# A decoder layer on eight cores: an eighth expert in halves, and weights loaded and split while the queries are made

## The chip, the cores and the metric

The kernel runs on the 8 cores of one Trainium2 chip, each with its own engines: TensorE (PE in the profile; PEld is its weight load), VectorE (DVE), ScalarE (ACT), GpSimd (POOL) and SyncE (SP), which issues all transfers here. Each core computes two of the 16 sequences, and the cores exchange nothing. The time is the device time of the slowest core in microseconds (us); lower is better.

## What is computed

One pre-norm decoder layer: self-attention with a distance penalty, cross-attention over a context of 722 rows, and a mixture of 16 experts of which each token uses 6.

```python
# x (16, 100, 512), ctx (16, 722, 512); 16 heads of 32; layernorm without weights
x = x + attn(layernorm(x), qkv_w, qkv_b, out_w, out_b, decay_alpha)   # logits - softplus(alpha) * |i - j|
x = x + xattn(layernorm(x), ctx, W_qkv, W_proj, b_proj)               # q from x, k and v from ctx
t = layernorm(x)
probs = softmax(t @ router_w.T + router_b); top 6, renormalised -> gate (tokens, 16)
out = sum over e of (t @ expert_w[e]) * gate[:, e]; out = out / sum(gate) + EPS * sum(top_p)
x = x + out
```

## The kernel before

A core has two batches of T = 100 tokens, 200 columns in all. Every large product is made of float16 pairs: each operand is a high part and a low part, and a product is three products (high x high, high x low, low x high). So each weight arrives in float32 in one of four `raw` buffers (1 MB each) and is split in chunks of 128 x 512: ScalarE writes the high part (`ew_hi`, `wop_hi` ..., `split` in the scalar block), VectorE the low part (`ew_lo` ...). For the context, POOL writes the low part. The list `PIECES` numbers the weights in the order of loading; `load(piece)` on SP waits until the piece four places earlier is split (`is_split`), because it takes over its buffer. `SPLIT_AT` says in which steps of the attention loop the chunks of a piece are split.

The stages in order of time:

1. Up to about 85 us: self-attention, in whose gaps TensorE fills in key and value products of the cross-attention (`fill("F1")` to `fill("F10")`, each emptied by ScalarE and VectorE in `evacuate`), then the queries (`Q_BANKS`, `qx_hi`, `qx_lo`). SP stacks keys and queries into `KS` and `QS` by transfers within the chip (`stack_keys`, `stack_queries`). wo and wp are the two output projections and share the place `wop`.
2. Then the loop over 8 units (4 head groups x 2 batches) of 6 steps (u, c). Per step: scores on TensorE, two exponentials on ScalarE (`P_hi` and the float32 copy `P32`, L828 and L829), their difference on POOL (`P_lo`, L598), weighted values on TensorE three steps later. Beside that VectorE takes maxima of the next unit's scores (`negm`, L1078, one in each of the steps 0 to 3), TensorE does fills, and a piece is split in steps 1, 3, 4, 5 (unit 4: 2 to 5): wp in unit 0, expert e in unit e + 1. `P32`, `P_hi` and `P_lo` are rings of PR = 4.
3. The first batch's tokens are ready in unit 6. The first NH = 7 experts are done in halves: their products on the first batch's 100 columns are fills `("E", e)` in units 6 and 7 and in the tail, ScalarE copies them to `plain`, and POOL multiplies them by the gates and adds them to `acc`. The fills of the tail stand in `tail1` to `tail6`: `X` is the second batch's projection, `T` the transposes of its normalised tokens, `R` the router, `G` the transposed gates, `I` the residual with which `acc` begins. `IDLE_TAIL` puts products in front of `T` and `G` whose result nobody uses (`keep_warm`, L1241).
4. The second batch's halves of those experts follow: TensorE (one bank each, `HALF_BANKS`), VectorE's multiplication by the gates (`tmp`, L975), POOL's addition (L612). Experts 0 and 1 go before `G`, since that waits for VectorE's router chain.
5. The nine experts `FULL` (7 to 15) run on all 200 columns in a ring of four pairs of banks (`EBANKS`): product i + 4 waits for multiplication i. VectorE's order is three pieces split, the seven halves, three pieces, then a piece and a multiplication in turn. The gates reach all partitions through a transfer out and back (`send_gates`: the first part for the NH experts, the second for the others).

A split weight lives in `ew[k % ESLOTS]`, ESLOTS = 7 places. All but one of these lie over something that is used up by then; `split_place_free` waits for that.

## Time and profile before

| | |
|---|---|
| time, median of 3 runs | 254.1 us (252.64 to 257.03) |
| the profiled execution | 253.72 us; span of its slowest core 251.9 us |
| spans of the eight cores | 246.2 to 251.9 us |
| TensorE busy | 223.5 us, 89% of the span |
| VectorE, ScalarE, POOL busy | 175.9, 151.1, 130.2 us |
| one unit of the loop | 10.5 to 11 us; the loop runs from about 90 to 179 us |

The page sums over stages with different limits, so the rows below are taken by stretch. Times are from the start of the span of core 0. A busy TensorE is not one at its peak: matmuls are pipelined and their ends are modelled.

### The profile page before, as it was taken

Reading aid. Unit: us, or ns where it says so; the run is one execution under the profiler, and the core shown is the slowest. Engines: PE = TensorE matmul, PEld = TensorE weight load, DVE = VectorE, ACT = ScalarE, POOL = GpSimd, SP = SyncE. Lnnn points to the kernel's source line nnn. Section 1 sums busy time; section 2 is a strip of 40 time slices with the busy share of each in tenths; the row PEclk is TensorE's granted clock in tenths of the full one; section 3 lists DMA queues with packets and bytes.
Section 4 is the critical chain, followed back from the end, with each engine's and each line's share of the span. In section 5 each row is a group of like instructions: output and inputs, shape, how many; then the busy total and the mean of one; then the engine's idle time right before and its main releaser. Section 6 shows DMA issues by size and latency. Waiting matters only on the chain.

```text
span 251.9 us, 6387 instructions; the slowest of 8 cores (246.2 to 251.9 us)
## 1 busy us (share of the span) xinstructions
PE 223.5 (89%) x2564; PEld 169.4 (67%) x2564; DVE 175.9 (70%) x314; ACT 151.1 (60%) x370; POOL 130.2 (52%) x133
## 2 busy tenths in 40 slices
PE   7576799999999799898998987898899699999994
PEld 3375346564586465675555655787779599999893
DVE  1746699587353467777888786897536894999743
ACT  2746899995472147787977877779524460951000
POOL 5089725621345014655656554567479508309593
PEclk9889999999999999999999997999999999999999
DMA  5999783300996995009927990000396059470001
GB/s 148 272 281 281 298 314 120 117 0 23 130 283 162 125 190 217 0 5 139 275 98 100 172 393 18 0 3 4 50 333 254 1 110 390 164 311 0 3 0 65
DMA packets 11752, 36.83 MB, mean 146 GB/s; under 512 B 5506, under 2 KB 6274, under 8 KB 8778
## 3 DMA queue, kind: packets, MB, share of 16 engines
q1 hardware_dynamic: 11724, 36.44, 52.9%
q8 instruction: 20, 0.33, 0.5%
q14 instruction: 8, 0.07, 0.1%
HBM read 30.96 MB, written 0.42 MB: 125 GB/s over the span
## 4 chain that ended last, share of the span: by engine, by line
PE 35%; DVE 19%; DMA 16%; ACT 14%; POOL 6%; issue 6%; SPq 3%; POOLq 1%; DVEq 0%; ACTq 0%
PE psum L1221 24%; DVE ew_lo L862 8%; DMA raw<-ctx 7%; DMA raw<-expert_w 6%; POOL acc L612 4%; ACT P_hi L828 3%; PE psum L1420 3%; DVE negm L1078 3%; ACT ew_hi L645 3%; ACT P L829 2%; DMA QS<-qx_hi 2%; POOL P_lo L598 2%; PE psum L1477 2%; PE psum L1446 1%; ACT probs L721 1%
## 5 line engine op out<-in xcount | busy, mean ns | idle before, releaser
L598 POOL TENSOR_TENSOR P_lo<-P,P_hi 128x400 f16<-128x400 f32 (+1 forms) x48 | 46.1, 961 | 46.1 <-ACT P L829 46.1
L1221 PE MATMUL psum<-nT_hi,ew_hi 128*128 128x100 f16 (+1 forms) x368 | 66.5, 224 | 1.1 <-DVE tmp L975 0.6
L1221 PE MATMUL psum<-nT_hi,ew_lo 128*128 128x100 f16 (+1 forms) x368 | 66.6, 224 | 0.0
L1221 PE MATMUL psum<-nT_lo,ew_hi 128*128 128x100 f16 (+1 forms) x368 | 66.5, 224 | 0.0
L862 DVE SCALAR_TENSOR_TENSOR ew_lo<-raw,ew_hi 128x512 f16<-128x512 f32 x64 | 49.4, 810 | 7.6 <-ACT ew_hi L645 7.5
L645 ACT ACTIVATE ew_hi<-raw 128x512 f16<-128x512 f32 x64 | 37.5, 628 | 15.5 <-DMA raw<-expert_w 10.6
L612 POOL TENSOR_TENSOR acc<-acc,tmp 128x800 f32<-128x800 f32 (+1 forms) x15 | 24.9, 1663 | 24.0 <-DVE tmp L975 22.1
L1221 PEld LDWEIGHTS psum<-nT_hi,ew_hi 128*128 128x128 f16 x368 | 36.0, 98 | 1.6 <-DVE tmp L975 0.8
L1221 PEld LDWEIGHTS psum<-nT_lo,ew_hi 128*128 128x128 f16 x368 | 36.0, 98 | 0.1
L1221 PEld LDWEIGHTS psum<-nT_hi,ew_lo 128*128 128x128 f16 x368 | 36.0, 98 | 0.0
L1078 DVE TENSOR_REDUCE negm<-psum 100x1 f16<-100x722 f32 x32 | 29.1, 908 | 7.6 <-PE psum L1420 7.1
L828 ACT ACTIVATE P_hi<-psum 128x400 f16<-128x400 f32 (+1 forms) x48 | 24.4, 507 | 14.1 <-PE psum L1477 13.6
L829 ACT ACTIVATE P<-psum 128x400 f32<-128x400 f32 (+1 forms) x48 | 24.3, 507 | 0.0
L1420 PE MATMUL psum<-KS,QS 96*100 96x361 f16 x64 | 15.6, 326 | 8.9 <-DVE negm L1078 7.5
L562 POOL TENSOR_TENSOR ctx_lo<-raw,ctx_hi 128x722 f16<-128x722 f32 x8 | 12.3, 1560 | 19.7 <-ACT ctx_hi L645 19.7
L1221 PE MATMUL psum<-ctx_hi,wx_hi 128*128 128x361 f16 x64 | 20.3, 317 | 0.6 <-DVE wx_lo L862 0.6
L1221 PE MATMUL psum<-ctx_hi,wx_lo 128*128 128x361 f16 x64 | 20.3, 317 | 0.0
L1221 PE MATMUL psum<-ctx_lo,wx_hi 128*128 128x361 f16 x64 | 20.2, 316 | 0.0
L1446 PE MATMUL psum<-VA,P_hi 128*128 128x65 f16 (+1 forms) x192 | 17.5, 193 | 1.1 <-POOL P_lo L598 1.0
L1221 PE MATMUL psum<-wx_hi,ctx_hi 128*128 128x512 f16 (+1 forms) x48 | 18.2, 379 | 0.0
L1221 PE MATMUL psum<-wx_lo,ctx_hi 128*128 128x512 f16 (+1 forms) x48 | 18.2, 379 | 0.0
L1221 PE MATMUL psum<-wx_hi,ctx_lo 128*128 128x512 f16 (+1 forms) x48 | 18.2, 379 | 0.0
(158 smaller groups left out, 506.4 us busy)
## 6 DMA issues: line engine op xcount, KB each, us to landing
raw<-expert_w SPq DMA_DIRECT2D x16, 1024.0 KB, 11.8
raw<-xqkv_w SPq DMA_DIRECT2D x3, 1024.0 KB, 8.8
raw<-ctx SPq DMA_DIRECT2D x4, 722.0 KB, 9.4
KS<-k_hi SPq DMA_DIRECT2D x8, 361.0 KB, 7.7
raw<-qkv_w SPq DMA_DIRECT2D x2, 1024.0 KB, 13.9
KS<-k_lo SPq DMA_DIRECT2D x4, 361.0 KB, 10.2
raw<-qkv_w SPq DMA_DIRECT2D x2, 512.0 KB, 7.4
raw<-out_w SPq DMA_DIRECT2D x1, 1024.0 KB, 5.8
```

The lines of the kernel that those rows point to most:

```text
L562: pool.tensor_tensor(lo[:, kd, :], raw_of(piece)[:, kd, :], hi[:, kd, :], ALU.subtract).then_inc(split_lo_pool, 1)
L598: pool.tensor_tensor(P_lo[r][0:m, 0:HB * T], P32[r][0:m, :], P_hi[r][0:m, 0:HB * T], ALU.subtract).then_inc(p_los, 1)
L612: pool.tensor_tensor(a, a, t, ALU.add).then_inc(e_add, 1)
L645: last = act.activation(split_of(piece)[0][:, kd, :], raw_of(piece)[:, kd, :], ACT.Copy, scale=weight_scale(piece))
L828: act.activation(P_hi[r][0:m, 0:HB * T], bank(4 + n % 2, m, HB * T), ACT.Exp, scale=SCALE)
L829: act.activation(P32[r][0:m, :], bank(4 + n % 2, m, HB * T), ACT.Exp, scale=SCALE).then_inc(p_exp, 1)
L862: dve.scalar_tensor_tensor(out=lo[:, kd, :], in0=raw_of(piece)[:, kd, :], scalar=weight_scale(piece), in1=hi[:, kd, :], op0=ALU.mult, op1= ...
L1078: dve.tensor_reduce(negm[:, h:h + 1], psum[0:T, bk:bk + 2, 0:SH], AX.XY, ALU.max, negate=True).then_inc(max_rd, 1)
L1221: mm = pe.matmul(dst, a, b, start=(n == 0), stop=(n == 3 * KD - 1), skip_group_check=parts > 1)
L1420: mm = pe.matmul(bank(max_bank(h) + i, T, SH), QS[0:SROWS, j, f, tokens(b)], KS[u // 2 % 2][0:SROWS, j, u % 2, SH * i:SH * i + SH], start= ...
L1446: pe.matmul(psum[:, 6 + u % 2, o:o + VW], P_hi[r][0:m, q], VA[b][0:m, c, h, :], start=(c == 0 and j == 0), stop=False, skip_group_check=True)
L1477: mm = pe.matmul(psum[0:m, 4 + n % 2, j * T:j * T + T], KS[u // 2 % 2][:, j, u % 2, c * P:c * P + m], QS[:, j, f, tokens(b)], start=True, ...
```

## The change

- **Eight experts in halves.** NH and ESLOTS go from 7 to 8. Experts 0 to 7 are done in halves, 8 to 15 on all columns. `HALF_BANKS` gets an eighth entry, bank 3. In the tail the early half of expert 6 moves in front of the second batch's transposes, expert 7's takes the place behind them, and five keep-warm products stand there in place of ten.
- **The eighth place.** `ew[0]` lies half over the first two of the bias rows (value and output bias of the self-attention), half in room of its own; every other place holds the expert with the next higher number (`ew[i + 1]`). To make room, `P32` has two buffers; the second exponential therefore waits until POOL has used the copy of two steps earlier.
- **Loads.** Expert 0 is loaded before the second half of the second context, and wp before SP waits for the self-attention. In front of the stacked queries SP issues experts 1 and 2 where it issued wp and expert 0.
- **Splits.** Expert 0 is split on ScalarE in front of F7 and on VectorE around F7; wp on both engines around F10. The first part of the context moves in front of F6 on ScalarE. In the loop unit 0 splits nothing; units 1 to 7 split experts 1 to 7.

```diff
-ESLOTS = 7
+ESLOTS = 8
...
-          ("xqkv", 2, KD), ("wo", 0, KD), ("xqkv", 0, KD), ("ctx1", 0, KD // 2), ("ctx1", 1, KD // 2), ("wp", 0, KD)]
-PIECES += [("expert", e, KD) for e in range(E)]
+          ("xqkv", 2, KD), ("wo", 0, KD), ("xqkv", 0, KD), ("ctx1", 0, KD // 2), ("expert", 0, KD), ("ctx1", 1, KD // 2),
+          ("wp", 0, KD)]
+PIECES += [("expert", e, KD) for e in range(1, E)]
...
-NH = 7
+NH = 8
...
-IDLE_TAIL = {"tail4": (("T", 1), 10), "tail6": (("G", 1), 8)}
+IDLE_TAIL = {"tail4": (("T", 1), 5), "tail6": (("G", 1), 8)}
...
-        ("tail1", [("E", 4)]), ("tail2", [("X", 1)]), ("tail3", [("E", 5)]), ("tail4", [("T", 1), ("E", 6)]),
+        ("tail1", [("E", 4)]), ("tail2", [("X", 1)]), ("tail3", [("E", 5), ("E", 6)]), ("tail4", [("T", 1), ("E", 7)]),
...
-for _unit, _piece in enumerate([PIECE["wp", 0]] + [PIECE["expert", e] for e in range(NH)]):
+for _unit, _piece in ((e, PIECE["expert", e]) for e in range(1, NH)):
...
-HALF_BANKS = (2, 3, 4, 5, 6, 7, 2)
+HALF_BANKS = (2, 3, 4, 5, 6, 7, 2, 3)
...
+        ew_hi = at("ew0_hi", [P, KD, D], F16)
+        assert cursor[0] <= rows_place + 2 * D * 4
...
-        P32 = ring("P32", PR, [P, HB * T], F32)
+        P32 = ring("P32", PR // 2, [P, HB * T], F32)
...
             elif name == "expert" and k == 0:
+                eng.wait_ge(v_ev, LB)
+                eng.wait_ge(ln1.bias, LB)
...
-            for piece in range(3, PIECE["ctx1", 1] + 1):
+            for piece in range(3, PIECE["wp", 0] + 1):
...
-            load(PIECE["wp", 0])
-            load(PIECE["expert", 0])
+            load(PIECE["expert", 1])
+            load(PIECE["expert", 2])
...
+            split_piece("ctx1", 0)
             evacuate("F6")
             attended_hi(1)
-            split_piece("ctx1", 0)
+            split_piece("expert", 0)
             evacuate("F7")
...
-                act.activation(P32[r][0:m, :], bank(4 + n % 2, m, HB * T), ACT.Exp, scale=SCALE).then_inc(p_exp, 1)
+                need(act, p_los, n - len(P32) + 1)
+                act.activation(P32[n % len(P32)][0:m, :], bank(4 + n % 2, m, HB * T), ACT.Exp, scale=SCALE).then_inc(p_exp, 1)
...
+            split_half("expert", 0, 0)
             evacuate("F7")
+            split_half("expert", 0, 1)
...
+            split_half("wp", 0, 0)
             evacuate("F10")
+            split_half("wp", 0, 1)
```

SP, from the load of the query weights (`xqkv_w`) to the stacked queries, before:

```order
L450 DMA raw0_92<-xqkv_w 128x2048
L450 DMA raw1_93<-ctx 128x1444
L450 DMA raw2_94<-ctx 128x1444
L485 DMA KS0_134<-ones 1x5776
L485 DMA KS1_135<-ones 1x5776
L480 DMA KS0_134<-k_hi_128 32x4x1444 x2
L480 DMA KS0_134<-k_lo_129 32x4x1444
L450 DMA raw3_95<-xproj_w 128x2048
L450 DMA raw0_92<-expert_w 128x2048
L471 DMA QS_136<-qx_hi_60 32x4x800
```

and of the change (`xproj_w` is wp):

```order
L459 DMA raw0_92<-xqkv_w 128x2048
L459 DMA raw1_93<-ctx 128x1444
L459 DMA raw2_94<-expert_w 128x2048
L459 DMA raw3_95<-ctx 128x1444
L459 DMA raw0_92<-xproj_w 128x2048
L494 DMA KS0_136<-ones 1x5776
L494 DMA KS1_137<-ones 1x5776
L489 DMA KS0_136<-k_hi_130 32x4x1444 x2
L489 DMA KS0_136<-k_lo_131 32x4x1444
L459 DMA raw1_93<-expert_w 128x2048
L459 DMA raw2_94<-expert_w 128x2048
L480 DMA QS_138<-qx_hi_60 32x4x800
```

Expert 0 and wp have moved in front of the keys, and two more experts stand between keys and queries.

ScalarE in unit 0, from step 3 to the first step of unit 1, before (`VA` is a value product's copy):

```order
L828 ACTIVATE P_hi3_144<-psum 128x400
L829 ACTIVATE P323_140<-psum 128x400
L645 ACTIVATE wop_hi_96<-raw3_95 128x512
L805 ACTIVATE QS_136<-psum 1x4x100
L828 ACTIVATE P_hi0_141<-psum 128x400
L829 ACTIVATE P320_137<-psum 128x400
L758 ACTIVATE VA1_133<-psum 128x16x32
L645 ACTIVATE wop_hi_96<-raw3_95 128x512
L828 ACTIVATE P_hi1_142<-psum 82x400
L829 ACTIVATE P321_138<-psum 82x400
L645 ACTIVATE wop_hi_96<-raw3_95 128x512
L828 ACTIVATE P_hi2_143<-psum 128x400
```

and of the change:

```order
L843 ACTIVATE P_hi3_144<-psum 128x400
L845 ACTIVATE P321_140<-psum 128x400
L820 ACTIVATE QS_138<-psum 1x4x100
L843 ACTIVATE P_hi0_141<-psum 128x400
L845 ACTIVATE P320_139<-psum 128x400
L771 ACTIVATE VA1_135<-psum 128x16x32
L843 ACTIVATE P_hi1_142<-psum 82x400
L845 ACTIVATE P321_140<-psum 82x400
L843 ACTIVATE P_hi2_143<-psum 128x400
```

The splits of `wop` are gone from the unit, and `P32` alternates between two buffers.

TensorE in the tail, around the transposes of the second batch (`ident,xn1`), before, from the last products of expert 5's early half to the first of expert 6's:

```order
L1221 MATMUL psum<-nT_hi_56,ew5_hi_103 128x100
L1221 MATMUL psum<-nT_lo_57,ew5_hi_103 128x100
L1221 MATMUL psum<-nT_hi_56,ew5_lo_104 128x100
L1241 MATMUL psum<-wop_hi_96 128x400 x10
L1227 MATMUL psum<-ident_49,xn1_55 128x100 x4
L1221 MATMUL psum<-nT_hi_56,ew6_hi_149 128x100
```

and of the change, from the last products of expert 6's early half to the first of expert 7's:

```order
L1245 MATMUL psum<-nT_hi_56,ew6_hi_105 128x100
L1245 MATMUL psum<-nT_lo_57,ew6_hi_105 128x100
L1245 MATMUL psum<-nT_hi_56,ew6_lo_106 128x100
L1265 MATMUL psum<-wop_hi_96 128x400 x5
L1251 MATMUL psum<-ident_49,xn1_55 128x100 x4
L1245 MATMUL psum<-nT_hi_56,ew7_hi_149 128x100
```

One more early half (48 products) stands in front of the transposes, and five keep-warm products fewer.

## Rows read from the trace of the kernel before

**Rows 1.** The list of cores: span and mean granted TensorE clock.
```profile
core 0: 251.9 us, clock 0.986
```
**Rows 2.** Busy time by stretch: length, then busy us (count) by engine, granted clock, DMA.
```profile
92.00:102.00 10.00, 10.00 (x98) 6.39 (x97) 6.96 (x9) 7.76 (x18) 4.69 (x5) 1.00 0.53 205
...
215.00:235.00 20.00, 20.00 (x236) 19.99 (x233) 20.00 (x27) 9.79 (x18) 7.82 (x4) 1.00 0.35 130
```
**Rows 3.** The chain of waits at the end of unit 0: start, us, what.
```profile
102.66 0.65 ACT wop_hi L645
...
104.27 0.91 DVE negm L1078
```
**Rows 4.** TensorE's timeline there: start, us, instruction, [idle before, releaser].
```profile
105.22 0.51 PE L1420 MATMUL psum<-KS,QS 96*100 96x361 f16 x2 [1.11 <-DVE negm L1078]
```
**Rows 5.** The chain of waits in the query stage.
```profile
79.11 5.51 DMA QS<-qx_hi
```
**Rows 6.** SP's timeline: the load in front of the queries.
```profile
64.20 0.69 SPq L450 DMA_DIRECT2D raw<-expert_w  x1
```
**Rows 7.** Transfers issued from 60 to 78 us: KB each, us to landing.
```profile
raw<-expert_w SPq DMA_DIRECT2D x1, 1024.0 KB, 14.0
...
KS<-k_lo SPq DMA_DIRECT2D x1, 361.0 KB, 10.9
```
**Rows 8.** Busy time by stretch, while keys are stacked; DMA share and GB/s come last.
```profile
66.00:68.00 2.00, 2.00 (x11) 0.91 (x10) 1.61 (x4) 0.29 (x1) 0.00 (x0) 1.00 1.11 124
```
**Rows 9.** VectorE's timeline around the second residual and the first maxima.
```profile
66.01 0.69 DVE L958 SCALAR_TENSOR_TENSOR X<-psum,X 100x512 f32<-100x512 f32 x1 [1.25 <-PE psum L1221]
...
84.02 0.69 DVE L996 SCALAR_TENSOR_TENSOR VA<-psum,VA 82x512 f16<-82x512 f32 x1 [2.19 <-ACT VA L758]
85.21 0.91 DVE L1078 TENSOR_REDUCE negm<-psum 100x1 f16<-100x722 f32 x1 [0.50 <-PE psum L1420]
86.44 0.91 DVE L1078 TENSOR_REDUCE negm<-psum 100x1 f16<-100x722 f32 x1 [0.32 <-PE psum L1420]
```
**Rows 10.** The chain of waits in the tail.
```profile
179.66 2.13 PE psum L1221 x48
...
186.61 1.69 PE psum L1241 x10
...
199.31 0.55 PE psum L1227 x4
```
**Rows 11.** VectorE's timeline in the tail.
```profile
200.37 7.30 DVE L862 SCALAR_TENSOR_TENSOR ew_lo<-raw,ew_hi 128x512 f16<-128x512 f32 x12
207.59 1.08 DVE L975 TENSOR_TENSOR tmp<-psum,gateB 128x400 f32<-128x400 f32 x2
...
214.26 0.57 DVE L975 TENSOR_TENSOR tmp<-psum,gateB 128x400 f32<-128x400 f32 x1 [0.63 <-POOL acc L612]
...
229.89 4.96 DVE L862 SCALAR_TENSOR_TENSOR ew_lo<-raw,ew_hi 128x512 f16<-128x512 f32 x4
...
244.25 0.99 DVE L975 TENSOR_TENSOR tmp<-psum,gateB 128x800 f32<-128x800 f32 x1 [1.38 <-PE psum L1221]
246.31 0.57 DVE L1204 TENSOR_TENSOR tmp<-psum,gateB 128x400 f32<-128x400 f32 x1 [1.07 <-PE psum L1221]
```
**Rows 12.** POOL's timeline at the end.
```profile
235.82 11.99 POOL L612 TENSOR_TENSOR acc<-acc,tmp 128x800 f32<-128x800 f32 x6 [2.74 <-DVE tmp L975]
```
**Rows 13.** The second gates' broadcast: SP's timeline, and landing of its first part.
```profile
200.71 0.99 SPq L506 DMA_DIRECT2D gateB<-gate_scratch  x2
...
gateB<-gate_scratch SPq DMA_DIRECT2D x1, 350.0 KB, 6.7
```
**Rows 14.** TensorE's waits from 178 us on: us in total, times, longest.
```profile
PE psum L1221 <- DVE tmp L975: 0.6, 1, 0.6
```
**Rows 15.** ScalarE's and POOL's timelines in unit 7, steps 0 to 3.
```profile
174.42 0.55 ACT L829 ACTIVATE P<-psum 128x400 f32<-128x400 f32 x1
...
171.43 2.14 POOL L598 TENSOR_TENSOR P_lo<-P,P_hi 128x400 f16<-128x400 f32 x2 [0.62 <-ACT P L829]
```

34 lines of the change are left out of this document (23 added, 11 removed).

## The prediction

> **What bounds the kernel now.** The first view is the list of cores: the profile is of core 0, the slowest, with a span of 251.9 us [rows 1]. Its execution took 253.72 us, so 1.8 us lie outside the span; the sums below are made against 253.72, which is 0.4 us under the median of the three runs (254.1). No change of less than about 2% (5 us) can be told from none by a measurement of this kernel.
>
> The second view is the table by stretch. From 215 to 235 us TensorE and VectorE are both busy for all 20.00 us [rows 2]: the end of the kernel, where the last nine experts run on all 200 columns, has two full engines. In the stretch 92 to 102, the first of the eight cross-attention units, TensorE is busy 10.00 of 10 us [rows 2], since the key and value products of the second batch are dealt into it. So work that is taken off ScalarE and VectorE in the first unit can only be worth something where TensorE stops, and it stops once: at 105.22 it had waited 1.11 us for VectorE's `negm` [rows 4]. The chain of waits says why: `negm` started at 104.27, behind a split of `wop` whose ScalarE half ran at 102.66 for 0.65 us [rows 3]. Every later unit has such a place too, with an expert's split in it.
>
> The third view is the chain in the query stage: nothing runs on the path but the transfer that stacks the queries, `QS`, 5.51 us from 79.11 [rows 5]. The fourth are the timelines of the tail, which carry most of the sum.
>
> **Part 1: the first unit loses its splits.** Units 0 to 7 split wp and experts 0 to 6 before; now units 1 to 7 split experts 1 to 7, and unit 0 none. Each unit from 1 on does the same work as before under another name, so the gain is the one stop: -1.1 us [rows 4]. The bounds: 0, if the next `negm` is late for another reason (TensorE is otherwise full there), and -2.6 if ScalarE's whole share (four of 0.65 us, [rows 3]) came off the path. I take -1.1, since the stop is a row of its own and the rest of the unit is full on TensorE.
>
> **Part 2: the moved splits.** Expert 0 (four on ScalarE, four on VectorE) goes between the value products of the first batch, wp around the last three fills before the maxima. VectorE's four for expert 0 are cut in two by the fill F7 and stand in front of the second residual; both engines wait for TensorE in that stretch, and at most 0.3 us would show. For wp only the second half matters: it stands after the last value evacuation (84.02, 0.69 us) and in front of the first maximum (85.21) [rows 9]. Two splits at 0.61 us (7.30 over twelve, [rows 11]) end at about 85.9 and push that maximum by 0.7 us. Between the maxima VectorE idles 0.32 us each time [rows 9], twice, so nothing is left: 0, with +0.7 as the bound. ScalarE has no work in those us that anyone waits for.
>
> **Part 3: the loads.** SP now issues expert 0 and then the second half of the context and wp before it stacks keys; experts 1 and 2 stand where wp and expert 0 stood, in front of `QS`. The second of those was issued at 64.20 [rows 6] and landed 14.0 us later [rows 7], at 78.2, just before the last of the three parts of `QS` at 79.11 [rows 5]. So `QS` follows directly on the load ahead of it, and each us by which that load is later is a us of the path. The bytes in front of it are the same two megabytes and the keys; but expert 2 waits until expert 0 is split (its last splits stand right before the residual at 66.01 [rows 9], so 1.8 us later), while wp is issued some five us earlier than before, as soon as the query weights are split. The queue is full with the keys at that time (1.11 from 66 to 68, at 124 GB/s) [rows 8], and a full queue hides the later issue; wp's tail holds the keys back a little. I take +0.4 us, bounds 0 and +1.8.
>
> **Part 4: P32 with two buffers.** The second exponential of a step now waits until POOL has subtracted two steps earlier. The tightest place I found is step 3 of unit 7: that exponential started at 174.42 and POOL's second subtraction back ended at 171.43 + 2.14 = 173.57 [rows 15], 0.85 us before, the smallest of the margins that I worked out. So 0; if POOL were a further us late in two steps of each unit it would be 0.15 x 16 = +2.4 us.
>
> **Part 5: the tail.** (a) On TensorE one expert on 200 columns becomes two halves of 100. The late one adds 2.13 us (48 products, [rows 10]); the full one takes away 4.12 us (the two halves of the last expert end 2.06 us apart, 244.25 to 246.31, where VectorE waits for TensorE, [rows 11]). (b) The early half of expert 6 now lies before the transposes of the second batch, in the place of five of the ten keep-warm products (1.69 us for ten, [rows 10]): 2.13 - 0.84 = +1.29 us on the start of the router's chain, which nothing hides, since the gate and all that follows hang on it. Expert 7's early half takes expert 6's old place. The keep-warm products also wait for ScalarE's copy of expert 5's half, which follows its normalisation as before and comes before TensorE gets there, at 186.61 + 2.13 = 188.74, so I add nothing for it. (c) The gates' broadcast: its first part was issued at 200.71 [rows 13] and landed 6.7 us later for 350 KB [rows 13], at 207.4, and VectorE's first multiplication stood at 207.59 [rows 11]: a tie. Now it carries 400 KB, 7.66 us if it goes by size, and it starts 1.29 later: 209.66. The seventh half reuses the bank of the first and waits for that multiplication: TensorE resumes at 201.15 (199.86 before, where the transposes end, [rows 10]), is at the seventh half at 201.15 + 4 x 2.13 = 209.67, and the bank is free at about 210.2: +0.55. (d) TensorE's 0.6 us of waiting for VectorE [rows 14] goes: VectorE has one split less in front of the multiplication that it waited for.
> The sum of the tail: +1.29 + 2.13 - 4.12 + 0.55 - 0.6 = -0.75 us. Bounds: -2.6 without (b) and (c), and -0.16 if VectorE and POOL decide. That is: the first multiplication is 2.07 later, one more half costs 1.2 ([rows 11], 207.59 to 214.26 for seven), one split of four less saves 2.45 and one multiplication of all columns 0.98; the series of six additions on POOL that ended the kernel (235.82, 11.99 us, [rows 12]) then starts 0.16 earlier and ends 0.16 earlier.
>
> A rule is weighed here. The row first: the last expert's four splits took 4.96 us where POOL was adding [rows 11], against 2.43 for four in the series of twelve in which POOL was idle. The Trainium skill, "SBUF — State Buffer", section "Who interferes with whom", says that a VectorE instruction with two inputs in SBUF contends with GpSimd's reads, as a lock for a whole instruction. The split is one; the trace agrees with it. By the row alone the last split would cost what it did; by the rule it would stay long in the new order too, and the moved splits of expert 0 would be long if POOL's context splits lay beside them (these move ahead with ScalarE's).
>
> **The sum.** -1.1 (part 1) + 0 (2) + 0.4 (3) + 0 (4) - 0.75 (5) = -1.45 us: 253.72 - 1.45 = 252.3 us.
>
> **Rivals.**
> *No change, 253.9 us.* VectorE and POOL decide the tail (-0.16), and the stop at 105.22 is filled by another wait, with the loads at +0.4: 253.72 + 0.2. For it: VectorE is full from 215 to 235, and a split beside POOL's additions doubles. Against it: in the last us VectorE waits for TensorE, 1.38 and 1.07 us [rows 11].
> *More, 248.9 us.* The first unit gives ScalarE's whole 2.6 and the tail its -2.6, with +0.4 for the loads: 253.72 - 4.8 = 248.9. For it: after the boundary ScalarE is the chain for some us. Against: TensorE is full in unit 0 and (b) is plain in the order.
> *Slower, 257.3 us.* `QS` is held up by the loads in front of it. A transfer of keys, crowded by two loads, landed 10.9 us after its issue [rows 7], against 5.51 for `QS`: +5.4 in place of +0.4, so 253.72 - 1.85 + 5.4 = 257.3. It decides from a delay of 1.85 us on, where it eats the other two gains. Against: the same bytes lay there before.
>
> **How the numbers follow.** Forecast 0.46, its own range 251.2 to 253.3; no change 0.27; more 0.14; slower 0.10; another wait, P32's among them, 0.03. The time is the likeliest case's, 252.3. The range 249.8 to 255.0 reaches from the forecast's own towards both sides and leaves out somewhat over half of "more" and of "slower". Faster by over 2% (under 249.0) needs all of "more": 0.05. Slower by over 2% (over 259.2): 0.03. Within: 0.92.
>
> **What would show it.** TensorE's stop of 1.1 us for `negm` at the end of unit 0 is gone, and unit 0 is about 1 us shorter, units 1 to 7 as long as before. `QS` lands within 0.5 us of 84.6. The transposes of the second batch start about 1.3 us later against the end of the last unit; TensorE waits some 0.5 us before the seventh half; from its resumption to its last product it takes 46.1 us (6 x 2.13 + 0.55 + 8 x 4.12), not 48.3. The prediction is wrong if the second exponentials wait for POOL, if `QS` lands after 86.5, or if TensorE waits for VectorE by more than 1 us in the last eight experts.

## The result and the profile after

The changed kernel takes 256.78 us (median of 4 executions, 254.22 to 257.78), the kernel before on the same chip 253.37 (251.22 to 257.03). The ratio is 1.0124, its 95% interval 1.0073 to 1.0175: slower, by less than 2%. (The prediction held that under 2% nothing could be told from no change; with these intervals half a per cent can.) The forecast was 252.3 us, its range 249.8 to 255.0: the time is outside, and it went the other way.

The ratios in this document leave out executions in which a die ran at a lower clock or which took over 1.5% more than the kernel's fastest; since some kernels here spread widely, the median of all executions stands beside the ratio.

The list of cores of the kernel after answers most of the question. It goes with [rows 1], where core 0 was the slowest:

```profile
core 0: 246.3 us, clock 0.985
core 1: 254.8 us, clock 0.973
core 2: 245.1 us, clock 0.993
core 3: 252.5 us, clock 0.978
core 4: 252.4 us, clock 0.980
core 5: 247.1 us, clock 0.985
core 6: 245.4 us, clock 0.986
core 7: 254.0 us, clock 0.963
```

Four cores are at 245 to 247 us, which the kernel before reached only on its fastest one (246.2 to 251.9), and four at 252 to 255. Below, an undisturbed core is one like those first four: its queries come in time, and TensorE hardly stops in its tail, which is the stretch from the maxima of the eighth unit to the last addition. Over four executions after and seven before (those of the group a below), the fastest core took 246.5 us before and 245.7 after in the mean, the slowest 252.2 before and 254.6 after. So there are two things to read: why an undisturbed core gained, and what holds up the others.

**The gain is there.** ScalarE writes the maxima of a unit into `QS` once per unit, so the distance of these rows is the length of a unit. ScalarE's timeline of the kernel after, core 0, these rows alone:

```profile
87.73 0.50 ACT L820 ACTIVATE QS<-psum 1x400 f16<-1x400 f32 x1
96.77 0.50 ACT L820 ACTIVATE QS<-psum 1x400 f16<-1x400 f32 x1 [1.20 <-PE psum L1453]
106.64 0.50 ACT L820 ACTIVATE QS<-psum 1x400 f16<-1x400 f32 x1 [0.62 <-PE psum L1453]
```

and the same of the kernel before:

```profile
90.36 0.50 ACT L805 ACTIVATE QS<-psum 1x400 f16<-1x400 f32 x1
99.58 0.50 ACT L805 ACTIVATE QS<-psum 1x400 f16<-1x400 f32 x1 [0.85 <-PE psum L1429]
110.45 0.50 ACT L805 ACTIVATE QS<-psum 1x400 f16<-1x400 f32 x1 [0.31 <-PE psum L1429]
```

The first two distances on core 0 are 9.04 and 9.87 us after, 9.22 and 10.87 before: 1.18 us less. It is the same on all eight cores; the next three units keep their length (10.8, 10.5, 10.8 in both).

**First loss: the queries on three cores.** The chain of waits of the kernel after, core 1, where [rows 5] had 5.51:

```profile
77.65 9.86 DMA QS<-qx_hi
...
87.55 0.84 PE psum L1444 x2
88.39 1.81 PE psum L1245 x6
```

and the table by stretch there (length, busy us by engine, then granted clock, DMA share, GB/s):

```profile
86.00:88.00 2.00, 0.45 (x2) 0.36 (x3) 0.00 (x0) 0.00 (x0) 0.00 (x0) 0.50 1.06 127
...
92.00:94.00 2.00, 2.00 (x13) 1.30 (x11) 0.94 (x2) 0.48 (x1) 0.00 (x0) 0.83 1.01 392
```

`QS` takes 4.3 us longer than in [rows 5], and TensorE, which had idled, goes on at a granted clock of 0.50 (1.2 of 2.4 GHz) for some 6 us. From the last issue of `QS` to the first scores it takes 9.9 us on core 1, 8.2 on core 7, 6.9 on core 3, 5.5 to 5.7 on the others; before it was 5.5 to 5.7 on all eight. The loads in front are why. The transfers issued from 60 to 70 us, core 1 (KB each, median us to landing):

```profile
raw<-expert_w SPq DMA_DIRECT2D x2, 1024.0 KB, 16.9
```

It is 12.1 on core 0, 15.7 on core 7, 14.9 on core 3; the load of expert 0 that stood there took 13.5 to 14.0 on all cores. Cores 1 and 7 are the two slowest, and their tails are undisturbed (80.8 and 81.1 us): in this execution the late queries set the time.

**Second loss: the tail, on core 4 above all.** The gates are first written to memory (`gate_scratch`) and then broadcast to all partitions (`gateB`) in two parts, the first for the halves. SP's timeline of the kernel before, core 0, up to [rows 13]:

```profile
199.35 0.32 SPq L501 DMA_DIRECT2D gate_scratch<-gateT  x1
```

and of the kernel after, core 4:

```profile
198.15 0.32 SPq L510 DMA_DIRECT2D gate_scratch<-gateT  x1
201.20 1.00 SPq L515 DMA_DIRECT2D gateB<-gate_scratch  x2
202.25 6.52 SPq L459 DMA_DIRECT2D raw<-expert_w  x3
```

its transfers from 190 to 215 us, and the first part of the broadcast alone (issued from 201.15 to 201.25):

```profile
gateB<-gate_scratch SPq DMA_DIRECT2D x2, 400.0 KB, 9.9
gate_scratch<-gateT SPq DMA_DIRECT2D x1, 6.2 KB, 3.0
```

```profile
gateB<-gate_scratch SPq DMA_DIRECT2D x1, 400.0 KB, 7.7
```

VectorE's timeline, the first multiplications of the halves [rows 11]:

```profile
208.95 1.06 DVE L995 TENSOR_TENSOR tmp<-psum,gateB 128x400 f32<-128x400 f32 x2 [2.11 <-PE psum L1245]
```

and TensorE's, where it waits:

```profile
209.58 0.22 PE L1245 MATMUL psum<-nT_hi,ew_hi 128*128 128x100 f16 x1 [0.86 <-DVE tmp L995]
...
214.56 0.20 PE L1245 MATMUL psum<-nT_hi,ew_hi 128*128 128x100 f16 x1 [1.76 <-issue]
```

Three things happen. The gates' 6.2 KB write is done 3.0 us after its issue (3.0 to 4.3 on all cores; 1.35 to 1.38 before, the distance of SP's two issues). The first part of the broadcast lands 7.7 us after its issue (9.9 is the middle of both parts), at 208.9, and VectorE waits 2.11 us for it (the row names TensorE, whose first late half was long done). On the other cores that part took 4.2 to 6.3 us, for the same 400 KB. And TensorE waits 0.86 us for the seventh half's bank (the place in PSUM that the first half's result leaves when VectorE has multiplied it) and then stops for 1.76 us in the middle of the eighth half, with no releaser at all. The tail takes 85.5 us on core 4, 82.7 on core 3, 80.6 to 81.1 on the others (81.0 to 82.8 before).

### The profile page after: what moved, and what is told of

It reads as the page before. It is cut to its first block, busy times and chain, and to the rows that moved or that the text cites. A ratio compares the mean times of both kernels' runs of the same rounds, so it can differ in the third digit from the quotient of the medians.

```text
span 254.8 us, 6478 instructions; the slowest of 8 cores (245.1 to 254.8 us)
## 1 busy us (share of the span) xinstructions
PE 225.0 (88%) x2607; PEld 170.0 (67%) x2607; DVE 172.4 (68%) x314; ACT 151.7 (60%) x371; POOL 130.9 (51%) x135
## 4 chain that ended last, share of the span: by engine, by line
PE 49%; DVE 14%; ACT 13%; DMA 13%; issue 5%; SPq 3%; POOL 2%; ACTq 0%; DVEq 0%; POOLq 0%
PE psum L1245 39%; DMA raw<-ctx 6%; DMA QS<-qx_hi 4%; PE psum L1444 3%; DVE ew_lo L878 3%; DVE negm L1102 3%; ACT P_hi L843 3%; ACT P L845 2%; ACT ew_hi L654 2%; POOL P_lo L607 2%; DMA gate_scratch<-gateT 2%; PE psum L1501 2%; PE psum L1470 1%; ACT probs L734 1%; PE psum L1265 1%
## 5 line engine op out<-in xcount | busy, mean ns | idle before, releaser
L878 DVE SCALAR_TENSOR_TENSOR ew_lo<-raw,ew_hi 128x512 f16<-128x512 f32 x64 | 47.2, 775 | 8.5 <-ACT ew_hi L654 8.4
L1102 DVE TENSOR_REDUCE negm<-psum 100x1 f16<-100x722 f32 x32 | 29.1, 908 | 14.9 <-PE psum L1444 14.6
L1245 PEld LDWEIGHTS psum<-nT_hi,ew_hi 128*128 128x128 f16 x384 | 37.6, 98 | 1.2 <-DVE gateT L1033 0.6
L1245 PEld LDWEIGHTS psum<-nT_lo,ew_hi 128*128 128x128 f16 x384 | 37.6, 98 | 0.1
L1245 PEld LDWEIGHTS psum<-nT_hi,ew_lo 128*128 128x128 f16 x384 | 37.5, 98 | 0.0
L621 POOL TENSOR_TENSOR acc<-acc,tmp 128x400 f32<-128x400 f32 (+1 forms) x15 | 23.8, 1588 | 23.4 <-DVE tmp L995 21.5
L1444 PE MATMUL psum<-KS,QS 96*100 96x361 f16 x64 | 16.4, 339 | 12.7 <-DVE negm L1102 6.4
L571 POOL TENSOR_TENSOR ctx_lo<-raw,ctx_hi 128x722 f16<-128x722 f32 x8 | 12.3, 1562 | 18.1 <-ACT ctx_hi L654 18.1
L1245 PE MATMUL psum<-ctx_hi,wx_hi 128*128 128x361 f16 x64 | 21.1, 329 | 0.6 <-DVE wx_lo L878 0.6
L1245 PE MATMUL psum<-ctx_hi,wx_lo 128*128 128x361 f16 x64 | 21.1, 329 | 0.0
L1245 PE MATMUL psum<-ctx_lo,wx_hi 128*128 128x361 f16 x64 | 21.0, 328 | 0.0
L995 DVE TENSOR_TENSOR tmp<-psum,gateB 128x400 f32<-128x400 f32 (+1 forms) x15 | 11.4, 766 | 10.7 <-POOL acc L621 8.0
## 6 DMA issues: line engine op xcount, KB each, us to landing
raw<-qkv_w SPq DMA_DIRECT2D x2, 1024.0 KB, 11.6
```

Source lines behind the costliest of these rows:

```text
L571: pool.tensor_tensor(lo[:, kd, :], raw_of(piece)[:, kd, :], hi[:, kd, :], ALU.subtract).then_inc(split_lo_pool, 1)
L621: pool.tensor_tensor(a, a, t, ALU.add).then_inc(e_add, 1)
L878: dve.scalar_tensor_tensor(out=lo[:, kd, :], in0=raw_of(piece)[:, kd, :], scalar=weight_scale(piece), in1=hi[:, kd, :], op0=ALU.mult, op1= ...
L995: return dve.tensor_tensor(t, src, g, ALU.mult)
L1102: dve.tensor_reduce(negm[:, h:h + 1], psum[0:T, bk:bk + 2, 0:SH], AX.XY, ALU.max, negate=True).then_inc(max_rd, 1)
L1245: mm = pe.matmul(dst, a, b, start=(n == 0), stop=(n == 3 * KD - 1), skip_group_check=parts > 1)
```

## The experiments

Medians are of all executions (in brackets their number, and how many of them the ratio uses), ratios against the kernel before on the same chip. The rows beginning with a, with c, d, e and f ran on five different chips (b_loads_behind with a, b_fetch with c), on which the kernel before had medians of 254.05, 254.24, 253.46, 254.54 and 254.48: across these groups compare ratios, not times.

| kernel | median us | ratio [95%] |
|---|---|---|
| a_loads_behind | 256.77 (4, 4) | 1.0098 [1.0025, 1.0171] |
| a_qs_on_act | 259.05 (4, 3) | 1.0175 [1.0090, 1.0260] |
| b_loads_behind | 255.14 (4, 4) | 1.0039 [0.9961, 1.0117] |
| a_behind_tail | 255.82 (4, 3) | 1.0040 [0.9954, 1.0127] |
| c_shift | 255.11 (10, 8) | 1.0035 [0.9993, 1.0077] |
| c_parts | 254.74 (10, 7) | 1.0009 [0.9963, 1.0056] |
| b_fetch | 256.08 (10, 9) | 1.0062 [1.0022, 1.0103] |
| c_best | 255.60 (10, 6) | 0.9999 [0.9946, 1.0051] |
| d_gates | 254.16 (12, 10) | 1.0014 [0.9978, 1.0050] |
| d_after_gates | 255.06 (12, 7) | 1.0014 [0.9973, 1.0055] |
| d_gates_shift | 251.92 (12, 11) | 0.9965 [0.9933, 0.9997] |
| d_before_gates | 253.04 (12, 11) | 0.9965 [0.9935, 0.9996] |
| e_hold | 249.68 (7, 4) | 0.9811 [0.9750, 0.9871] |
| e_shift_only | 257.37 (6, 4) | 1.0104 [1.0035, 1.0174] |
| e_behind_shift | 256.03 (12, 6) | 1.0017 [0.9969, 1.0066] |
| e_gates_shift | 253.68 (12, 11) | 0.9987 [0.9941, 1.0032] |
| f_after_hold | 259.11 (12, 4) | 0.9931 [0.9874, 0.9988] |
| f_before_hold | 253.56 (12, 9) | 0.9978 [0.9935, 1.0022] |

What the tail showed in their profiles, as ranges over the eight cores: from the issue of the gates' write to that of the broadcast; landing of the broadcast (mean of its parts); the second packet of TensorE's code from the gates' write on, counted from that write (queue q8 in windows of half a microsecond; the first comes on the write or within 4 us of it); the longest stop of TensorE without a releaser; and the tail.

| kernel | write | broadcast | code | stop | tail |
|---|---|---|---|---|---|
| before | 1.4 | 5.1 to 9.7 | 10.5 to 15 | 1.0 | 81.0 to 82.8 |
| after | 3.0 to 4.3 | 5.5 to 9.9 | 7.5 to 13.5 | 1.8 | 80.6 to 85.5 |
| a_loads_behind | 2.9 to 3.5 | 5.5 to 10.2 | 7.5 to 14.5 | 3.1 | 79.7 to 87.9 |
| c_shift | 1.4 to 1.7 | 5.3 to 9.0 | 9.5 to 14 | 3.4 | 79.1 to 86.4 |
| e_shift_only | 1.4 | 5.7 to 10.3 | 8.5 to 16 | 3.9 | 79.1 to 87.6 |
| d_gates | 2.9 to 4.9 | 4.7 to 7.7 | 9 to 12.5 | 2.3 | 80.4 to 84.8 |
| d_gates_shift | 1.4 | 5.2 to 7.4 | 9 to 12.5 | 2.7 | 79.1 to 83.7 |
| f_after_hold | 2.9 to 3.6 | 4.9 to 5.9 | 7 to 9.5 | none | 79.9 to 82.7 |
| e_hold | 1.4 | 4.4 to 5.9 | 7 to 8 | none | 79.1 to 79.6 |

### The queries

a_loads_behind:

```diff
-            load(PIECE["expert", 1])
-            load(PIECE["expert", 2])
             sp.wait_ge(q_lo, KD)
             stack_queries()
+            load(PIECE["expert", 1])
             stack_keys(1)
+            load(PIECE["expert", 2])
```

> The change, with one edit: the loads of experts 1 and 2 stand behind the stacking of the queries (QS) and no longer in front of it. Queue theory: QS lands late on cores 1, 3 and 7 of the changed kernel (first scores 6.9 to 9.9 us after its last issue, 5.5 to 5.7 on the other five and on all cores of the kernel before) because it stands in SP's queue behind two loads that landed slowly there. Then all eight cores show 5.5 to 5.8 us here, no core loses TensorE's clock at 86 to 92 us, the slowest core falls to what cores 3 and 4 take for their tails (about 250 to 250.5 us to the last addition), and the time is 252 us or less, under the kernel before. Contention theory (the loads slow QS by their traffic, and so do those of the other cores): QS still takes over 6.5 us on some core, and the time stays near 256. Tail theory (the slowest core is made by the gates' late broadcast alone): QS may be mended, the time stays at 254 to 256.

`QS` took 5.25 to 5.45 us on all eight cores, as the queue theory has it, and the time hardly moved: 256.77 us, ratio 1.0098. So the late queries come from the place of these loads, and the tail alone is enough for the loss. The tail is even clearer here. TensorE's timeline on core 7:

```profile
208.22 0.22 PE L1245 MATMUL psum<-nT_hi,ew_hi 128*128 128x100 f16 x1 [2.35 <-DVE tmp L995]
...
214.53 0.24 PE L1245 MATMUL psum<-nT_hi,ew_hi 128*128 128x100 f16 x1 [3.09 <-issue]
```

The second stop begins 69 recorded products behind the first product of the seventh half, that is in the eighth half, whose bank had long been free. On core 3 of this kernel and on core 4 of the kernel after it begins at the same 69th product: a place in the program, not an event. The DMA queues in the window 211.25 to 211.50 us on core 7:

```profile
q1 hardware_dynamic: 9, 0.04, 46.3%
q8 instruction: 1, 0.02, 43.0%
```

A packet of instructions is under way just when TensorE stops; 43% of 16 engines' quarter microsecond is 1.7 us on one engine. It ends at 213.0, and TensorE goes on 1.5 us later. It is so in all 20 kernels: of 51 stops without a releaser (0.4 us and more, behind the gates' write) 50 end 1.2 to 1.6 us behind the end of a packet of q8, and the other 0.9. The clock then adds to it (stretches of the same core):

```profile
214.00:216.00 2.00, 1.47 (x19) 1.46 (x19) 0.57 (x1) 0.00 (x0) 1.66 (x3) 0.64 0.96 315
216.00:218.00 2.00, 2.00 (x20) 1.90 (x18) 1.02 (x2) 1.39 (x3) 0.84 (x2) 0.51 0.93 393
```

b_loads_behind is the same edit in the kernel before:

> The kernel before, with the same edit: its loads in front of QS (wp and expert 0) stand behind it. Since QS took 5.5 to 5.7 us there on all eight cores, queue theory gives no gain: 253 to 254.5 us, and slower if the later wp (its first chunk is split in step 1 of unit 0) holds up the first unit. If it falls by over 2 us, QS was held up in the kernel before as well, in executions that the profile does not show.

255.14 us against 254.05: no gain, as expected.

a_qs_on_act issues `QS` from ScalarE's queue, with the loads left where they are:

```diff
+            act.wait_ge(q_lo, KD)
+            for r, part in enumerate((qx_hi, qx_lo, qx_hi)):
+                act.dma_start(QS[HD * r:HD * r + HD, :, :, :], part[:]).then_inc(qs_ld, 16)
             split_half("wp", 0, 0)
```

> The change, with one edit: QS is issued from ScalarE's own DMA queue, in front of its first two splits of wp; the loads of experts 1 and 2 stay where they are on SP, so their traffic is the same and only the place in a queue is gone. Queue theory: QS takes 5.5 to 6.5 us on every core even where loads are in flight, and the time is 252 to 253 us. Contention theory: on the cores whose loads are in flight at that time QS takes 7 to 10 us as before, and the time stays near 256.

`QS` took 5.86 to 6.03 us on every core, while the loads still took 12.0 to 15.5: it was the place in the queue, and the other traffic costs it half a microsecond at most. The time forecast was wrong, since the edit has a cost that I had left out. The chain of waits on core 0:

```profile
77.61 0.63 ACTq L806
...
85.02 1.20 DVE wop_lo L874 x2
86.22 0.29 DVE negm L1098
```

The three issues occupy ScalarE for 2 us, the splits of wp behind them come later, and VectorE's share of them (the row `wop_lo`) now stands on the path in front of the first maxima, which come 6.9 us after the first scores and not 5.7.

### The order in the tail

a_behind_tail adds to a_loads_behind, with the unused products moved as the expectation says (the lines of that are left out here):

```diff
-        ("tail4", [("T", 1), ("E", 7)]), ("tail5", [("R", 1)])
+        ("tail4", [("T", 1)]), ("tail5", [("R", 1), ("E", 7)])
```

> The change with the loads behind QS as in the first kernel, and another order in the tail: the early half of expert 7 stands behind the second batch's router product, and no longer in front of it; two unused products in front of the transposes in place of five, six in front of the router product. The step (b) of the prediction says that what stands in front of the transposes and of the router delays the gates' chain one for one: the gates' write should then start about 1 to 1.5 us sooner after the last unit than in the first kernel, the broadcast land as much sooner, and TensorE not wait before the seventh half on any core; 1 to 1.5 us under the first kernel, so about 250 us. If VectorE and POOL decide the end it is the same as the first kernel within 0.5 us.

The tails are 79.9 to 80.9 us on four cores, as on the undisturbed ones of a_loads_behind, and 84.8 to 86.3 on the others: no gain from the order. But the gates were not written sooner (32.9 us after the eighth maxima on core 0, 32.2 in a_loads_behind): VectorE had them ready 0.6 us earlier, and TensorE came to their transposes 2.2 us after that, since the moved half and the eight unused products now stood in front of them. So this run does not test whether an earlier start would help.

### Where TensorE's code is loaded

c_shift is a_loads_behind with `IDLE_PRODUCTS` (unused products at four places in unit 5) 0 in place of 5 and none in front of the transposes; only unused products go.

> As a_loads_behind (the change with the loads of experts 1 and 2 behind QS), but 25 products fewer of those that nobody uses: none of the 4 x 5 in unit 5, none of the five in front of the second batch's transposes. The work that counts is the same; TensorE's instructions only stand some 50 places earlier in its program. Code theory: the packets of queue q8 load TensorE's instructions at fixed places of its program; in the change one of them falls on the gates' write (0.5 to 1 us behind its issue; the write then takes 3.0 to 3.5 us in place of 1.36), and the one after it falls among the broadcast and the loads (at 7.5 to 10 us, on the slow cores at 13.5 to 14), where TensorE runs out of instructions for 3 us. Here the first packet should come at 1.6 to 2.5 us as in the kernel before, the write take 1.4 to 2 us, the stall of 2.5 to 3 us in the middle of the eighth half be gone or under 1.2 us on every core, and the time fall by 2 to 4 us, to 253 to 254.5. Size theory (the first part of the broadcast is larger by 50 KB and that is what holds TensorE): write and stalls as in a_loads_behind, time 256 to 257.

The write took 1.36 to 1.39 us on seven cores and 1.66 on one, so that part holds. The stops did not go (2.4 and 3.4 us on cores 0 and 4), so the other half of the code theory fell: the next packet was late on these two (13.2 and 14.2 us, 9.6 to 11.2 on the others), though the first packet came behind the write as foreseen. A slow broadcast alone does not make it late: core 7 had the slowest, 9.0 us, and its packet at 9.8. And the cores lost 1 to 2.2 us in the last unit (12.5 to 13.7 us in place of 11.5 on seven of them), with mean granted clocks of 0.951 to 0.978: the products in unit 5 had been worth something.

b_fetch puts 40 tiny unused products at the start of the kernel before:

```diff
-WARM_UP = 20
+WARM_UP = 16
             keep_warm(WARM_UP_BANK, qx_hi, WARM_UP)
+            for _ in range(40):
+                pe.matmul(psum[0:1, WARM_UP_BANK, 0:1], qx_hi[:, 0, 0:1], qx_hi[:, 0, 0:1], start=True, stop=True)
```

> The kernel before, with 16 in place of 20 warming products at the very start and 40 products of one column behind them, whose results nobody uses; nothing else is touched, and TensorE idles there. Its program from the first transposes on stands 36 products (about 72 instructions) later. Code theory: the packet that came 2.0 to 3.5 us behind the issue of the gates' write now comes about 1.5 us sooner, at 0 to 1.5 us; the write takes about 3 us in place of 1.36 on all cores, TensorE runs dry by 1 to 3 us in the late halves or the first full experts on the cores with a slow broadcast, and the kernel is slower by 2 to 3 us (256 to 257). Size theory, or any other that does not rest on where the code stands: 253.5 to 254.5 as before.

It is 0.62% slower (interval 0.22 to 1.03). SP's timeline on core 1:

```profile
195.59 0.33 SPq L501 DMA_DIRECT2D gate_scratch<-gateT  x1
199.17 0.98 SPq L506 DMA_DIRECT2D gateB<-gate_scratch  x2
```

The write took 2.95 to 4.2 us on six cores, 1.35 and 1.40 on two. Thirty-six more products that nobody uses, 190 us earlier, delay the gates. How the two are tied together is seen in the kernel after, core 0, where the write was issued at 196.05 and SP went on at 199.08. Its DMA queues in the window 197.05 to 197.15 us:

```profile
q8 instruction: 1, 0.02, 60.7%
```

60.7% of 16 engines' tenth of a microsecond is 0.97 us: the packet ends at 198.0, and SP goes on 1.1 us behind it. In all 66 cases, over the 20 kernels and their cores, in which SP waited over 2 us, a packet lay there and SP went on 1.0 to 1.2 us behind its end. Where the write was quick, its packet came 1.1 us or more behind the write's issue (core 0 of b_fetch, cores 1 and 3 of c_shift); but packets that came at 1.5 to 2.1 us held the write up too (cores 1, 3 and 7 of the kernel after), so what decides between the two is not shown.

e_shift_only is the change with 21 unused products fewer and nothing else:

```diff
-IDLE_TAIL = {"tail4": (("T", 1), 5), "tail6": (("G", 1), 8)}
+IDLE_TAIL = {"tail4": (("T", 1), 0), "tail6": (("G", 1), 4)}
-IDLE_PRODUCTS = 5
+IDLE_PRODUCTS = 4
-WARM_UP = 20
+WARM_UP = 12
```

> The change itself with one edit: the 21 unused products fewer of d_gates_shift, nothing else. If the place of TensorE's code against the gates' write is the largest single cause, the write takes 1.36 us, and the kernel is 1.5 to 2.5 us faster than the change: 254 to 255. If QS or the broadcast is, it stays at 255.5 to 257.

The write took 1.36 to 1.40 us on all cores, and the time did not fall (257.37). The write's collision is shown, but it is not the largest cause: stops of 2.0 to 3.9 us stayed on four cores.

### The broadcast's size and pieces

c_parts is a_loads_behind with the broadcast in three parts:

> As a_loads_behind, but the gates' broadcast goes in three parts (experts 0 to 3, 4 to 7, 8 to 15) in place of two (0 to 7, 8 to 15); order and bytes are the same. Size theory: the first multiplication waits for 200 KB and not for 400, so VectorE does not wait for the broadcast, TensorE does not wait in front of the seventh half (1.5 to 2.8 us on the slow cores of a_loads_behind), and the time falls by 2 to 3 us, to 254. Code theory: the write still takes 3 us or more and TensorE still runs dry in the eighth half by 2.5 to 3 us on the cores with a slow broadcast; it only reaches that place earlier, so the gain is at most 1 us: 255.5 to 257.

254.74 us: TensorE still waits up to 2.2 us for a bank and stops for up to 2.8. It lies between the theories.

c_best put everything together that seemed right by then:

> All that should help, together: the change with the loads behind QS, expert 7's early half behind the second batch's router product (two unused products in front of that product, two in front of the transposed gates, none in front of the transposes), the broadcast in three parts, no unused products in unit 5 and 16 at the start. If QS, code and broadcast are the causes, QS takes 5.3 to 5.5 us everywhere, the gates' write about 1.4 us, the first multiplication does not wait, no stall over 1 us, and the tail from the eighth maxima to the last addition is 79.5 to 81 us on all cores: 249 to 251 us, which is under the kernel before by 1 to 2%. If TensorE still runs dry in the tail on some core, 253 to 255.

It did not hold: 255.60 us, stops up to 2.1 us, tails of 79.1 to 83.5, and again the loss in the last unit, since it has no unused products in unit 5.

d_gates gives the halves' gates a place of their own for each batch, so that a partition gets 3200 bytes at once:

```diff
-                    sp.dma_start(gateB[:, es, tokens(b)],
+                    sp.dma_start(gateH[b] if part == 0 else gateF[:, :, tokens(b)],
```

> As a_loads_behind, but the gates of the experts in halves lie in a piece of their own for each batch, so that the first part of the broadcast writes 3200 bytes in one piece to each partition (128 pieces) and not eight pieces of 400 bytes (1024); bytes and order are the same, the second part is as before. Piece theory (the broadcast is slow on a crowded core by the number of its pieces): the first part lands in 3 to 4.5 us on every core in place of 5.5 to 10, VectorE does not wait for it, TensorE does not wait in front of the seventh half; the load of TensorE's code may still come late, so the time is 253 to 254.5 in place of 256.8. If the gates' source, and not the number of pieces, is what is crowded, it lands in 5 to 9 us as before, and the time is 256 to 257.

The worst landing fell from 10.2 to 7.7 us (mean of the two parts, only the first of which is in one piece), the longest stop from 3.1 to 2.3. The time is 254.16, but on another chip: the ratios are 1.0098 and 1.0014, and their intervals overlap.

> The change itself, with the loads of experts 1 and 2 in front of QS as it has them, and the gates of the halves in one piece as in d_gates. Both are causes and the slowest core of eight decides: if the late QS is worth something by itself it shows now that the tail is shorter: one or more cores have QS at 7 to 10 us, and the time is 1.5 to 3 us over d_gates (255 to 256.5). If the late QS did not matter, the two agree within 0.5 us.

255.06 against 254.16 by the medians, with the same ratio: the profiled execution had `QS` late on one core by 0.4 us only. What the late queries cost by themselves is not settled by this pair.

> As d_gates, with 21 unused products fewer ahead of the gates' write (12 at the start in place of 20, 4 in place of 5 at the four places in unit 5, none in front of the second batch's transposes, 4 in place of 8 in front of the transposed gates), so that the load of TensorE's code comes behind the gates' write as in c_shift, while unit 5 keeps its products (c_shift lost 1 to 2 us in unit 7 without them, at a lower granted clock). Code theory: the write takes 1.36 us, the tail from the eighth maxima to the last addition is 79 to 80.5 us on most cores, and the kernel is 1 to 2 us faster than d_gates: 251.5 to 253, under the kernel before. If the place of the code only moves the stall, within 0.5 us of d_gates.

d_gates_shift, with the three edits of d_gates and e_shift_only together, is the first that beats the kernel before, by 0.35%. Its cores 1, 3, 5 and 7 still have stops of 2.0 to 2.7 us.

> The kernel before with the gates of its seven halves in one piece (2800 bytes for each partition). Its first part landed in 4.5 to 7.5 us and VectorE waited for it on one core of eight, so there is little to win: 253 to 254. If it gains as much as the change does from the same edit (2 us or more), the slow broadcast was a cost of the kernel before as well.

The kernel before gains the same 0.35% from its gates in one piece: a little of the crowding was there too, and against it the change is worth nothing yet.

> The change with the loads behind QS and the 21 unused products fewer; the broadcast in small pieces as the change has it. Against d_gates_shift it shows what the pieces are worth where the code stands well: 0.5 to 1.5 us if the slow broadcast still holds up TensorE's code on some cores (252.5 to 253.5); nothing if the write's collision was all (252).

256.03 us (ratio 1.0017): without the pieces the code's place is worth nothing to be seen; a broadcast of 8.0 to 9.7 us on four cores, stops of up to 3.4.

> The change with the 21 unused products fewer and the gates in one piece, and the loads of experts 1 and 2 in front of QS as the change has them. Against d_gates_shift it shows what the loads in front of QS cost where the tail is mended: if QS lands 1.5 to 4 us late on the slowest core in a good part of the executions, 1 to 2 us (253 to 254); if not, 252.

Ratio 0.9987 against 0.9965 with the loads behind `QS`. `QS` was late by 0.8 us on core 3. The direction is the expected one, but the two intervals overlap.

### The loads behind the broadcast

e_hold adds one line to d_gates_shift:

```diff
             send_gates(1)
+            sp.wait_ge(half_mul, 2)
             while nxt[0] < len(PIECES):
                 load_next()
```

> As d_gates_shift, but SP issues the loads behind the second batch's gates only when VectorE has made its second multiplication of the late halves (about 205 us in place of 197). If the loads in flight are what holds up TensorE's code and slows the broadcast of the neighbouring core, the packet that came 12 to 12.5 us behind the gates' write on cores 1, 3, 5 and 7 comes at 9 to 10.5 us on all cores, the stop of 2 to 2.7 us in the middle of the products is under 0.5 us everywhere, and the time is 0.5 to 2 us under d_gates_shift (250 to 251.5). If the loads are then late themselves, TensorE waits for split weights from expert 11 or 12 on, and it is slower: 253 to 256. If the code is late for another reason, the stops stay.

249.68 us, 1.9% faster than the kernel before (interval 1.3 to 2.5; four of its seven executions, at 248.3 to 249.7, the others at 254.9 to 257.7). SP's timeline on core 7:

```profile
195.31 0.32 SPq L512 DMA_DIRECT2D gate_scratch<-gateT  x1
196.69 0.80 SPq L517 DMA_DIRECT2D gateB<-gate_scratch  x2
204.62 11.41 SPq L461 DMA_DIRECT2D raw<-expert_w  x4
```

its transfers from 190 to 225 us, and the cores:

```profile
raw<-expert_w SPq DMA_DIRECT2D x4, 1024.0 KB, 9.0
gateB<-gate_scratch SPq DMA_DIRECT2D x2, 400.0 KB, 5.8
```

```profile
core 0: 243.7 us, clock 0.993
...
core 2: 246.4 us, clock 0.972
core 3: 247.8 us, clock 0.970
```

These three are the fastest and the two slowest of the eight. From the gates on TensorE has no wait of over 0.4 us on any core, its next packet of code comes at 7 to 8 us where d_gates_shift had 9 to 13, and all tails are 79.1 to 79.6 us. The loads, issued 7 us later, land in 9.0 us and are in time.

f_after_hold is that one line in the change, f_before_hold in the kernel before.

> The change itself with one line: SP waits for VectorE's second multiplication of the late halves before it issues the loads behind the second batch's gates. If these loads in flight are the tail's main cost, the broadcast lands in 5 to 7 us on all cores, TensorE's next code packet comes at 7 to 10 us, the tail from the eighth maxima to the last addition is under 81.5 us on every core, and the time falls from 256.5 to 250.5 to 253 (the gates' write still takes 3 us, and QS is still late on a core in some executions). If code place and pieces are needed as well, it stays over 254.

The one line takes the waits out of the tail: broadcast 4.9 to 5.9 us, no stop, bank waits of at most 0.5. The tails are 79.9 to 81.8 us on seven cores and 82.7 on core 3, over the 81.5 expected on two. The median of all twelve, 259.11 us, misses the 250.5 to 253 expected: only 4 of 12 executions lie at 252.2 to 253.0; in six, at 256.7 to 260.1, one to three cores of odd number took 254.8 to 258.3 us beside others at 252.7 at most. Late queries would look like this (cores 1, 3 and 7 in the kernel after), and d_gates_shift, whose loads stand behind `QS`, had 11 of its 12 at 250.7 to 254.1; but no profile caught one of the six, so it is not shown.

> The kernel before with the same line. Its tail took 81.0 to 82.8 us and 81.0 undisturbed, so there are 0.5 to 1.5 us to win: 252 to 253.5. Against f_after_hold and e_hold it shows what the change is worth where the tail is not crowded: by the prediction's terms 1 to 2 us, so f_before_hold should lie 0 to 2 us over f_after_hold and 2 to 3.5 over e_hold.

253.56 us, ratio 0.9978: the kernel before has little to win, since its tails were at most 1.8 us over the undisturbed 81.0.

## Why the prediction was wrong

**Part 1** was right: -1.18 us for -1.1, in the first two units, and without the stop of [rows 4]. **Part 2** was right: 5.7 us from the first scores to the first maxima in both kernels; a_qs_on_act shows the bound (+0.7) turned into +1.2 where those splits come later. **Part 4** was right: no second exponential waits for POOL. TensorE waits for POOL's subtraction in the loop as before (1.0 us once, 0.2 us once on core 0 of both kernels), and the units keep their length.

**Part 5 (a)** was right: on core 0 TensorE resumed at 196.55 and ended its last product at 242.79, 46.2 us for 46.1. The nearness is partly luck: the forecast's own terms add up to 46.3, with 0.55 of waiting before the seventh half, and core 0 had no wait there but a stop of 0.34 us in the eighth half. **(b)** was right in size: on the chain of core 0 the transposes start 10.08 us behind the last weighted values (176.07 to 186.15) and not 8.64 (179.66 to 188.30), +1.44 for +1.29. That this delay costs its full length is not shown.

**Part 5 (c)** is the step that failed, and part 3 the other. I let the broadcast start 1.29 us later, let it land by its size in 7.66 us, and got +0.55 us of waiting for the bank. The write in front of it took 3.0 to 4.3 us and not 1.35, since TensorE's code, which the new order of the tail puts elsewhere, meets it. The landing does not go by size: the first part took 4.2 to 7.7 us for the same 400 KB, by the loads in flight; core 4 met the 7.66 by luck. On core 0 the two errors cancelled (3.0 + 4.8 us for 1.35 + 6.7 before), and VectorE did not wait. And behind it stood a stop that my sum had no term for, TensorE out of instructions. On core 4 of the kernel after, wait and stop are 0.86 + 1.76 us. In a_loads_behind, whose queries are in time, the slowest tail is 87.9 us beside 79.7 on an undisturbed core of the same kernel: 8.2 us in place of 0.55, of which 2.35 are the wait and 3.09 the stop. e_hold and f_after_hold show the cause: with the loads away, and the slow write unchanged in f_after_hold, the stops are gone and at most 0.5 us of the waits is left.

The rule that the prediction weighed changed no term, but its row is not the whole picture: in the kernel before four splits that started at 226.58, 0.16 us ahead of an addition of POOL, took 2.48 us, and the last four of the kernel after, at 224.49, took 2.48 as well, with POOL adding from 224.65. The splits of 4.96 us did not come back on core 0.

**Part 3** failed on three cores. That a full queue hides the later issue was read from core 0, and core 0 bore it out again (5.5 us). On core 1 the load of expert 2, issued at 64.1, landed after 18.5 us, 4.9 us later than the last issue of `QS`, and the queries landed another 4.9 us later, at 87.5: 9.9 us in place of 5.9, and past the 86.5 that the prediction named as a sign of being wrong. The rival "slower" named the mechanism and nearly its time (257.3), with a chance of 0.10. It is not the only cause: without it (a_loads_behind) the time is the same. Either loss by itself is larger than the gain.

**The sum** failed for a reason common to both: it was made on one core. The terms give -1.45 us for a core that nothing disturbs. The nearest to such a comparison is the mean over the cores of f_after_hold and f_before_hold, 247.8 and 249.2 us, but in only 4 and 9 executions of 12. The time is that of the slowest of eight, and in the profiled execution transfers disturbed four cores (spans of 252.4 to 254.8 us beside 245.1 to 247.1). In [rows 13] the broadcast was "a tie" with the first multiplication, 0.2 us apart. I counted that tie at its mean. Core 7 of the kernel before had lost it already: its first part landed in 7.5 us, and its first multiplication stood 7.56 us behind the broadcast's issue where the other cores had 6.8 to 6.95.

## What to carry to other kernels

Where the slowest of several cores is the time, look at a transfer's landing on every core before you price a change around it; here a margin of 0.2 us on one core was a loss on another. A small transfer that the path waits for should not have megabytes of prefetch issued right behind it, on this core or on its neighbour: let the prefetch wait until the small one has been used, if it still lands in time (here 7 us later: the slowest tail went from 83.7 us in d_gates_shift to 79.6 in e_hold). And an idle time "issue" in the middle of products that wait for nobody was a load of code here: look for a packet of an instruction queue there.
